# Spacing GpSimd's row scatters by clears on GpSimd itself

## The edit

The waits on VectorE's and ScalarE's progress before each scatter go, with the bookkeeping of the slot. Behind each scatter GpSimd clears a tile of 128x36 three times, each clear waiting for the one before. The clears also stand behind the scatters after the sweep's end, which had no waits.

```diff
+        IDLE = sb("IDLE", [P, 36])
...
+            py = Chain(S["p_y"])
+
             def scatter(l, n):
                 w.wait_ge("d_ri", 16 * l + n + 1)
                 w.wait_ge("a_d", 16 * l + n + 1)
                 if l == 0:
                     w.wait_ge("z_b0", 16 * 8)
                 for k in range(K1 if l else K0):
-                    keep_pace(l)
                     e.indirect_dma_start(
...
+                    for _ in range(3):
+                        e.memset(IDLE[:, :], 0.0).then_inc(*py.up())
+                        w.wait_ge("p_y", py.n)
                     yield from pause(1 + k % 2)
-
-            at_now = [0, 0]
-
-            def main(u, slot):
-                at_now[:] = [u, slot]
-
-            def keep_pace(l):
-
-                u, slot = at_now
-                if 0 <= u < NU:
-                    if l == 0:
-                        w.wait_ge(("d_cap", "d_cap", "d_mx", "d_mx", "a_ex", "a_ex")[slot], 2 * u + (1, 2, 1, 2, 2, 2)[slot])
-                    else:
-                        w.wait_ge(("d_mx", "a_ex", "d_mx", "a_ex", "a_ex", "a_ex")[slot], 64 + 2 * u + (1, 1, 2, 2, 2, 2)[slot])
...
-            sweep(0, main, nothing, finish_of(0), None, [])
+            sweep(0, nothing, nothing, finish_of(0), None, [])
...
-            py = Chain(S["p_y"])
-
-            sweep(1, main, nothing, finish_of(1), y_add(), [])
+            sweep(1, nothing, nothing, finish_of(1), y_add(), [])
```

## What the kernel has to compute

```python
x = x + L0_xattn(layernorm(x), ctx, ctx, mask, ...)   # 16 heads, 8 batches x 256 queries, 120 keys
x = x + L0_ffn(layernorm(x), ...)                     # 64 experts, top 8 of softmax, capacity 128, plus a shared FFN
x = x + L1_xattn(layernorm(x), ctx, ...)              # the same shape, with biases, no mask
x = x + L1_ffn(layernorm(x), ...)                     # 32 experts, top 6 in 2 of 4 groups, 16 anchors (one per token), plus a shared FFN

# L0_ffn, the routed part
w, idx = top_k(softmax(x @ gate_w), 8); w = w / w.sum(-1)
slot = min(pos, 128)                                  # pos: rank of the token within its expert
buf = zeros((64, 129, 256)).at[e_flat, slot].set(x[tok])
y = expert_ffn(buf)[e_flat, slot] * w                 # summed over the 8 experts of a token
```

## Baseline

| what | value |
|---|---|
| median of 3 runs | 1243.96 us |
| profiled execution, time | 1239.27 us |
| its span | 1237.3 us |
| granted TensorE clock, mean | 0.829 |
| TensorE busy | 1001.4 us (81%) |
| VectorE busy | 645.2 us (52%) |
| GpSimd busy | 530.0 us (43%) |
| ScalarE busy | 495.3 us (40%) |
| scatters of the change (L807) | 240, 234.9 us busy |
| chain that ended last, by engine | PE 50%, issue 12%, DMA 6%, "another core or an unknown queue" 5% |

### Profiler output for the unedited kernel

The page is one execution under the profiler, slowest core; times in us unless marked ns, Lnnn a source line. Parts: engine busy times, 40 slices in busy tenths (PEclk is TensorE's granted clock), DMA queues, the critical chain, the costliest instruction groups (busy, mean ns, idle before and its releaser), DMA issues.

```text
span 1237.3 us, 23382 instructions
## 1 busy us (share of the span) xinstructions
PE 1001.4 (81%) x6378; PEld 721.0 (58%) x6378; DVE 645.2 (52%) x3258; ACT 495.3 (40%) x1612; POOL 530.0 (43%) x529
## 2 busy tenths in 40 slices
PE   6888887765879999858898888576479899999993
PEld 3566555543545778736665666443357677776562
DVE  3476556532312444465876665345245455555675
ACT  1477556433200333415655453131135444454331
POOL 1000445655600445549814454535035455555432
PEclk9598788776989999976987785568689999999755
DMA  9954511103500998465331121265565665443876
GB/s 311 349 206 156 193 61 68 55 22 110 151 19 16 313 344 287 129 238 198 120 116 67 67 76 66 89 200 181 186 189 175 193 178 168 148 138 77 273 241 205
DMA packets 160592, 197.25 MB, mean 159 GB/s; under 512 B 28888, under 2 KB 144429, under 8 KB 158418
## 3 DMA queue, kind: packets, MB, share of 16 engines
q1 hardware_dynamic: 94706, 111.91, 29.4%
q0 software_dynamic: 22272, 48.08, 10.5%
q10 hardware_dynamic: 43488, 35.78, 9.0%
HBM read 112.44 MB, written 98.98 MB: 171 GB/s over the span
## 4 chain that ended last, share of the span: by engine, by line
PE 50%; issue 12%; ACT 8%; DVE 8%; DMA 6%; another core or an unknown queue 5%; SPq 5%; ACTq 2%; POOL 2%; POOLq 0%; DVEq 0%
PE PS L274 18%; PE PS L610 8%; PE PS L626 6%; PE PS L437 4%; PE PS L415 4%; ACT R L947 3%; PE PS L399 3%; DMA yb<-YT,DI 3%; PE PS L278 3%; PE PS L279 2%; DVE MX L1199 2%; PE PS L619 1%; SPq L671 1%; ACT R L955 1%
## 5 line engine op out<-in xcount | busy, mean ns | idle before, releaser
L807 POOL DMA_INDIRECT buf<-R,RI x240 | 234.9, 979 | 346.8 <-DVE RI L1333 127.5
L843 POOL DMA_INDIRECT yb<-YT,DI x192 | 186.8, 973 | 276.3 <-DVE DI L1356 124.3
L610 PE MATMUL PS<-R,XT 128*128 x640 | 167.4, 389 | 4.1 <-DVE XT L1363 3.5
L274 PE MATMUL PS<-R 128*128 128x256 f32 (+2 forms) x352 | 132.1, 520 | 37.0 <-DMA R<-in_ctxT 8.7
L1042 ACT ACTIVATE YT<-PS,WC 128x256 f32<-128x256 f32 x224 | 106.4, 475 | 120.0 <-DMA yb<-YT,DI 47.4
L1363 DVE COPY XT<-PS 128x256 f32<-128x256 f32 x224 | 94.4, 422 | 87.0 <-PE PS L279 75.1
L610 PEld LDWEIGHTS PS<-R,XT 128*128 128x128 f32 x640 | 116.6, 214 | 14.6 <-issue 6.8
L274 PEld LDWEIGHTS PS<-R 128*128 128x128 f32 (+1 forms) x352 | 78.5, 241 | 72.7 <-issue 43.3
L626 PE MATMUL PS<-R,AT 128*128 (+1 forms) x320 | 113.6, 441 | 0.9 <-ACT AT L1100 0.9
L1094 ACT ACTIVATE SL<-PS 128x128 f32<-128x128 f32 (+1 forms) x160 | 42.6, 266 | 163.1 <-PE PS L610 119.2
L415 PE MATMUL PS<-C,R 128*120 128x128 f32 x512 | 90.0, 322 | 17.6 <-issue 16.1
(11 more groups left out here) (194 smaller groups left out, 1855.9 us busy)
## 6 DMA issues: line engine op xcount, KB each, us to landing
BX<-buf SPq DMA_DIRECT2D x224, 140.0 KB
R<-in_egu SPq DMA_DIRECT2D x64, 256.0 KB
yb<-Z ACTq DMA_DIRECT2D x16, 1024.0 KB
R<-yb SPq DMA_DIRECT2D x16, 1024.0 KB, 4.8
R<-yb SPq DMA_DIRECT2D x16, 768.0 KB
buf<-Z ACTq DMA_DIRECT2D x8, 1120.0 KB, 10.4
R<-in_ed SPq DMA_DIRECT2D x64, 128.0 KB
buf<-Z SPq DMA_DIRECT2D x40, 140.0 KB
```

Source lines behind the costliest of these rows:

```text
L274: m = e.matmul(out_, left, right, start=(i == 0), stop=(i == len(pairs) - 1))
L610: x = e.matmul(PS[:, 2 + j % 2, 0:2 * wd], XT[:, j % 3, k, :], src[:, bass.ds(regs[j], 1), k * 2 * wd:(k + 1) * 2 * wd].rearrange("p a n - ...
L807: e.indirect_dma_start(out=(buf1 if l else buf0)[:, :], out_offset=bass.IndirectOffsetOnAxis(ap=RI[:, n % 6, k:k + 1].bitcast(U32), axis=0 ...
L843: e.indirect_dma_start(out=yb[:, :], out_offset=bass.IndirectOffsetOnAxis(ap=DI[:, j:j + 1].bitcast(U32), axis=0), in_=YT[:, i % 3, :], in ...
```

## A guess before measuring

The prediction took the chain through the two attentions, broken by stops from dense scatters, as the bound. About 50 us of stops, less GpSimd's floor, left 25 + 15 = 40 off 1244: 1204 us, range 1170 to 1250.

## Measured

New time over old: 1.0231, so slower.

The changed kernel takes 1270.83 us (median of 10 runs, 1264.01 to 1276.19) against 1243.72 for the kernel before in the same runs: a ratio of 1.0231, interval 1.0191 to 1.0272. It is slower by 1.9 to 2.7%, outside the range forecast. A ratio here compares fast runs alone, as some executions of the kernel before fall into a slower state, so it need not be the quotient of the two medians beside it. The profiled executions span 1260.3 us after and 1237.3 before, so the traces show 23.0 us of the loss.

A forecast was written before the change was run, and what follows sets the result against it.

The forecast's parts named there:

- three cost some 0.65, so scatters stand about 1.9 us apart: Behind each GpSimd scatter: three dependent clears, 0.15 us or less each plus 0.08 per step, stretch the 1.28 us spacing.
- GpSimd's floor: Scatters' own end: near 363 us in the first layer, hidden; near 855 in the second, allowing 20 to 24 us gain.
- dense scatters stop the other engines, and spacing them removes the stops: In both attentions: back-to-back scatters starve engines of instructions; spacing them recovers about 50 us before GpSimd's floor.
- the 25 forecast for that layer: First layer: 25 us gained from removed stops, its scatters' end hidden behind the shared matmuls.
- the second stop: Second layer, 16.05 us from 837.13: read as no engine getting on; about 12 to 15 us to be removed.
- the gain at a spacing of 1.9 us: Whole kernel: fewer stops in the two attentions save 40 us off 1244.
- the 15 forecast: Second layer: 15 us gained, with at most 20 to 24 possible because of GpSimd's floor.
- The way to slower that was named: Scatters' number causes stops; at 1.9 us the second layer's last come late, about 1270 us; slower by over 2%: 0.13.

## Looking back

### Why the prediction was wrong

**Main cause: the spacing.** The changed kernel is slower because three clears set GpSimd's scatters 2.28 us apart, and at that rate GpSimd itself is the chain: 128 scatters end at 397 us in layer 0, where TensorE waits 27.04 us for them, and 112 end at 902 us in layer 1, where it waits 59.36 us. Four kernels that differ only in what stands between the scatters show it (the ratio is to the kernel before, run beside each; the last row is of an earlier series, in which that kernel took 1243.72 us and not 1235.42):

| between scatters | spacing us | time us | ratio | first tile in layer 0 / 1 at us |
|---|---|---|---|---|
| nothing | 1.28 (within a tile) | 1262.62 | 1.0263 | 408.25 / 907.37 |
| one clear | 1.90 | 1173.24 | 0.9546 | 355.51 / 818.85 |
| three clears, no wait behind the last | 2.09 | 1224.6 | 0.9961 | 379.43 / 869.43 |
| three clears, each waited for (the change) | 2.28 | 1270.83 | 1.0231 | 400.81 / 906.41 |

From 1.90 to 2.28 the ratio rises by 0.0685, some 84 us, and the first tile of layer 1 comes 87.6 us later; 0.38 us times 240 scatters is 91 us, so nearly all of the added spacing is paid 240 times. The kernel before, with back-to-back runs held by other engines' progress, had its first tiles at 399.84 and 880.70.

The spacing is paid in two ways. At the end of a layer the expert stage waits for the last scatters. On the way there VectorE waits until a scattered tile frees its slot in the ring of six slots that hold the tiles' rows: 65.6 us at 2.28, 26.6 at 2.09, 9.9 at 1.90, and none in the kernel before. At 2.28 TensorE in turn waited 36.2 us for the rows that VectorE wrote late.

**The step that failed: "three cost some 0.65, so scatters stand about 1.9 us apart".** The prediction added the clears to the old spacing of 1.28 us, as if the 0.30 us ahead of a scatter stayed what it was. The clears were priced a little high (0.52 for three measured); the gap ahead of a scatter behind a clear is 0.78 us. With the wait behind the last clear taken away it is still 0.60. So 0.18 is the wait, and another 0.30 comes with the step from a clear to a scatter: 0.48 missed against 0.13 too much on the clears, 0.35 to 0.38 us in all. It mattered because the prediction had GpSimd's floor within 25 us of the next stage's start: the forecast end of layer 1's scatters was 855 us and they ended at 902. With 2.28 its own sum gives 642.59 + 112 x 2.28 = 898, past the 880.70 at which the stage's first matmul ran before (the 879.61 of the sum is the start of a load). The ring of six, by which late scatters hold back VectorE, stood in no term.

**Right: dense scatters stop the other engines, and spacing them removes the stops.** With the clears the share of the chain in "another core or an unknown queue" fell from 5% to 1%, the chain's stop of 18.81 us went, and layer 0's shared FFN, TensorE's last work before the expert stage, ended at 373.77 instead of 399.26. These 25.5 us sooner were then lost in the wait for GpSimd. That they match the 25 forecast for that layer is luck, as the waits for the ring had already taken a part: with one clear the same FFN ended at 337.95 + 7.17 = 345.12. Scatters with nothing between them brought stops of 14.78, 15.35 and 13.91 us back. How a scatter holds the others up stays open: the rows show engines that issue nothing, not what they lack. The Trainium skill, DMA: Bandwidth & Descriptors, section on queues, rings and completion order, says that each DMA engine serves its queue rows in turn, packet by packet, and that one row carries the runtime's refills among other things; that instructions waited behind scatters there would fit, but no run here shows it.

**Misread: the second stop.** The prediction took 16.05 us of "issue" from 837.13 as a stop in which no engine gets on. The chain runs through SyncE there, between weight loads and the clears of the padding rows; TensorE was busy 12.04 of the 16.05 us at the full clock. A stop like the first is the "issue" of 10.61 us from 798.17, in which TensorE did nothing, at half the clock. The windows of the kernel before (span, us, then busy us of TensorE, its weight loads, VectorE, ScalarE and GpSimd, the clock, the DMA share and GB/s):

```profile
272.45:291.26 18.81, 4.68 (x48) 3.42 (x41) 0.86 (x3) 0.01 (x1) 12.08 (x13) 0.59 0.05 11
798.17:808.78 10.61, 0.00 (x1) 0.03 (x2) 0.84 (x4) 0.98 (x4) 6.89 (x8) 0.50 0.29 108
837.13:853.18 16.05, 12.04 (x43) 6.65 (x41) 10.89 (x61) 2.73 (x5) 9.73 (x11) 1.00 0.52 181
```

**Too small: the gain at a spacing of 1.9 us.** 40 of 1244 us was forecast for it, a ratio of 0.968; one clear, with 1.90 us, reached 0.9546, some 56 us. In the traces the term that was mis-sized is layer 0's: forecast 25, it was 399.84 - 355.51 = 44.3. The two profiled executions lie 69.9 us apart, 14 more than the 56: the one of the kernel before, 1239.27 us, is of the earlier series. How these 14 us divide over the layers is not shown, but all of them would still leave layer 0 above its 25. One part the sum did not hold is the first scatter: the old waits held it until 119.58, though its row numbers were written at 104.41, and without them it starts at 105.81. In layer 1 the start moved by 880.70 - 818.85 = 61.9, so 17.5 beyond layer 0's gain. That is near the 15 forecast, but by luck in part, as the 15 counted the misread stop.

**The way to slower that was named had the right time for a reason that was half wrong.** It said 1270 us, by stops that come from the number of scatters and stay at 1.9 us, and by last scatters of layer 1 that come late with the tail behind them. The last scatters did come late, but at 2.28 us and not at 1.9. No long stop stayed, neither at 1.90 nor at 2.28 us; the engines idled for scatters that had not been issued or had not landed. That 1270 was met is luck.

### What to carry to other kernels

When an engine is made to pace itself, multiply the new period by the number of repeats and set it against the time at which the results are needed: here 0.38 us times 240 is 91 us, more than the 56 us that pacing at 1.90 us won. A ring of buffers behind the paced engine hands its pace on to the engines that fill the ring, so look there for waits too: here VectorE stood 65.6 us for it. Price the period from a row in which the two instructions really alternate; the gap between two of a kind (0.30 us) says nothing of the gap behind another kind (0.60 to 0.78). The spacing here had a price on either side, so try two of them: at 1.28 us the other engines stopped, at 2.28 they waited, and at 1.90 the kernel was 4.5% faster than before (interval 3.5 to 5.6%).

### What was not expected of the hardware

- A scatter starts 0.30 us after a scatter but 0.60 us after a clear that nothing waits for, and 0.78 us after one that it waits for. Why the first two differ is open.
- In the stop of 14.78 us with nothing between scatters, GpSimd ran some 10 scatters and TensorE 17 matmuls, ScalarE did next to nothing, and the granted clock was 0.50, the lower of its two levels (1.2 of 2.4 GHz). The DMA share was 0.08, so this stop is not one of full DMA engines:

```profile
253.76:268.54 14.78, 6.90 (x17) 3.17 (x16) 0.38 (x4) 0.00 (x1) 9.47 (x10) 0.50 0.08 23
```

- At 1.90 us no such stop is left in the chain, and the granted clock is higher: from 100 to 250 us it is 0.80 with nothing between scatters, 0.86 with the change and 0.91 with one clear. The windows' rows with nothing between them, and with one clear:

```profile
100.00:250.00 150.00, 121.66 (x1020) 85.08 (x1022) 79.36 (x322) 80.76 (x279) 65.82 (x68) 0.80 0.30 101
```

```profile
100.00:250.00 150.00, 120.68 (x1304) 91.13 (x1303) 101.16 (x426) 101.45 (x351) 84.14 (x150) 0.91 0.31 105
```

TensorE is busy as long in both, but runs 1304 matmuls in place of 1020, and VectorE 426 instructions in place of 322, at a DMA share of 0.30 and 0.31.
